# A two-part graph network: staging between layers in blocks, the root term as a tile of the edge loop, one semaphore per gather slot, the last norm fused

## The chip, the cores and the metric

One core of one Trainium2 chip. The time is microseconds (us) of the device for one execution. Engines: TensorE (PE, its weight loads PEld), VectorE (DVE), ScalarE (ACT), GpSimd (POOL), and SyncE (SP), which here only issues DMAs.

## The reference, cut to what matters

3125 nodes of 256 features, 53125 edges sorted by destination. A first part (attention over the edges, then a layer norm) gives x1. The second part has five layers over the same edges:

```
deg = 1 + number of edges that leave a node;  dinv = deg ** -0.5;  h = x1
for l in range(5):
    xl  = h @ W[l] + b[l]
    ee  = edge_attr @ We[l] + be[l]
    msg = dinv[src] * dinv[dst] * relu(xl[src] + ee)
    agg = sum of msg over the edges of each dst
    conv = agg + relu(xl + root[l]) / deg
    hbn = (conv - mean) * rsqrt(var + eps) * gamma[l] + beta[l]   # mean, var over the nodes
    if l < 4: hbn = relu(hbn)
    h = hbn + h
out = layernorm(x1 + h)                                           # over the features
```

## The kernel before, in words

Features lie on partitions (two halves `a` of 128) and nodes along the row in `hT` (h), `acc` (conv) and `x1T` (x1). The change leaves the first part as it is, except that the edges' transposed attributes are now written in sorted order; it concerns the two last blocks, from L1020 to L1296.

A layer has a staging and an edge loop. In the staging (25 tiles of 128 nodes, and one of padding) ScalarE copies a tile of `hT` (L1089), TensorE multiplies it by W (L1044, four matmul instructions a tile), VectorE adds the bias (L1127), SyncE stores the rows to `gcn_table` in HBM (L1020), TensorE turns the rows back (L1054), ScalarE makes relu(xl + root) (L1096) and VectorE writes it, times dinv, into `acc` (L1134).

The edge loop takes 416 tiles of 128 edges, 26 rounds (`k`) of 16 slots (`c`). The edges are cut in 16 chunks, and slot c takes the k-th tile of chunk c. For each tile GpSimd gathers the rows of the 128 sources by an indirect DMA into slot c of `xg` (helper `gathers`, L210), TensorE makes the edge term from `attr_in` (L1064), VectorE makes a one-hot matrix of the destinations (L1147) and the sum of row and edge term (L1151), ScalarE the relu (L1105), TensorE sums over the destinations (L1074), and VectorE adds that to a window of 128 columns of `acc` (L1167). The gathers of four slots count one semaphore `cxg_in[g]`; VectorE copies four columns of indices for the next round into `idx` when a group is used up (L220), and GpSimd waits for them before each group. SyncE loads attributes in groups of four tiles (L1027). Each engine runs its own list in a loop written by `pipelined`, in which a stage that leads by m works m tiles ahead; semaphores are the only order between engines.

After the loop VectorE multiplies each half by dinv (L1184), takes the moments (L1188, L1192), ScalarE the root (L1111), VectorE scale and shift (L1197 to L1200), ScalarE applies them to a whole half (L1114), and VectorE adds relu of it to `hT` (L1204), the first half at once and the second in blocks; the next staging begins after the first of these blocks. After the last layer a block of its own adds `x1T` (GpSimd, L1233), turns tiles (L1244), takes moments (L1265, L1270), root (L1255) and inverse (L1275), and VectorE writes the rows (L1281), which SyncE stores (L1292).

```
NC, KT = 16, 26          # slots of a round, rounds
NT, NTILE = 416, 26      # edge tiles, node tiles with the one of padding
pipelined(pe,  [(3, edge_term), (0, sums)])
pipelined(dve, [(2, add_rows), (0, load_bases), (0, add)])
```

## Time and profile before

| | us |
|---|---|
| median of 3 runs | 4347.27 (4345.19 to 4352.08) |
| span of the profiled execution | 4341.2 |
| PE, DVE, ACT, POOL busy | 3300.4, 3067.6, 1840.1, 2910.8 |
| granted TensorE clock, mean | 0.951 |

The profiled execution's own time is its span; the median lies 6.1 us above it. A span runs from the first to the last instruction of the program. In the rows below L12 is line 12 of the kernel; "idle before" is the time in which that engine stood still just before these instructions, with what ended it. Times without a unit are us, the mean, minimum, median and maximum of one instruction are ns. The clock is a share of 2.4 GHz.

### The profile page before, as it was taken

Reading aid. Unit: us, or ns where it says so; the run is one execution under the profiler, and the core shown is the slowest. Engines: PE = TensorE matmul, PEld = TensorE weight load, DVE = VectorE, ACT = ScalarE, POOL = GpSimd, SP = SyncE. Lnnn points to the kernel's source line nnn. Section 1 sums busy time; section 2 is a strip of 40 time slices with the busy share of each in tenths; the row PEclk is TensorE's granted clock in tenths of the full one; section 3 lists DMA queues with packets and bytes.
Section 4 is the critical chain, followed back from the end, with each engine's and each line's share of the span. In section 5 each row is a group of like instructions: output and inputs, shape, how many; then the busy total and the mean of one; then the engine's idle time right before and its main releaser. Section 6 shows DMA issues by size and latency. Waiting matters only on the chain. (4 is left out here: it accounts for less than half of the span.)

```text
span 4341.2 us, 106325 instructions
## 1 busy us (share of the span) xinstructions
PE 3300.4 (76%) x21755; PEld 2649.1 (61%) x21755; DVE 3067.6 (71%) x10262; ACT 1840.1 (42%) x4408; POOL 2910.8 (67%) x3005
## 2 busy tenths in 40 slices
PE   5899994888887777767777767777677777677775
PEld 4898883555556666546666556566566666565663
DVE  3666667777776777776777777777767777777777
ACT  3344443555544443434344344344434334443433
POOL 1777764777753777746777737777367777377774
PEclk8899997999988999989999989999899999899997
DMA  5677663666652555535555535555355554355552
GB/s 153 209 208 208 205 176 102 190 194 196 193 162 74 155 156 154 155 100 153 155 156 155 152 99 156 155 156 154 95 156 155 156 155 143 106 156 155 156 154 88
DMA packets 387496, 668.04 MB, mean 154 GB/s; under 512 B 73118, under 2 KB 213228, under 8 KB 387321
## 3 DMA queue, kind: packets, MB, share of 16 engines
q0 software_dynamic: 140960, 385.28, 30.4%
q1 hardware_dynamic: 230681, 254.24, 19.3%
q10 hardware_dynamic: 15808, 28.06, 1.7%
q14 instruction: 38, 0.31, 0.0%
q8 instruction: 9, 0.15, 0.0%
HBM read 609.56 MB, written 57.74 MB: 154 GB/s over the span
## 5 line engine op out<-in xcount | busy, mean ns | idle before, releaser
L210 POOL DMA_INDIRECT xg<-gcn_table,idx x2080 | 2001.0, 962 | 931.0 <-issue 492.4
L1074 PE MATMUL ps<-S,ring_b 128*128 128x128 f32 x8320 | 1350.0, 285 | 638.3 <-ACT ring_b L1105 633.1
L1074 PEld LDWEIGHTS ps<-S,ring_b 128*128 128x128 f32 x8320 | 1137.3, 191 | 1052.7 <-ACT ring_b L1105 511.2
L1105 ACT ACTIVATE ring_b<-ring_a,dinv_src 128x256 f32<-128x256 f32 x2080 | 1057.4, 508 | 1617.8 <-DVE ring_a L1151 1617.6
L1151 DVE TENSOR_TENSOR ring_a<-ps,xg 128x256 f32<-128x256 f32 x2080 | 874.5, 420 | 614.0 <-DMA xg<-gcn_table,idx 569.5
L1064 PE MATMUL ps<-conv,attr_in 128*128 x4160 | 1254.6, 384 | 15.1 <-DMA attr_in<-attr_T 15.1
L1167 DVE TENSOR_TENSOR acc<-acc,ps 128x256 f32 x2080 | 862.8, 415 | 157.4 <-PE ps L1074 157.0
L1064 PEld LDWEIGHTS ps<-conv,attr_in 128*128 128x128 f32 x4160 | 640.6, 194 | 18.6 <-issue 16.2
L1147 DVE TENSOR_SCALAR S<-iota_f,dst_rel 128x128 f32<-128x128 f32 x2080 | 631.5, 304 | 0.3 <-issue 0.2
L210 POOL DMA_INDIRECT xg<-xl_table,idx x416 | 435.9, 1048 | 171.6 <-issue 112.5
L210 POOL DMA_INDIRECT xg<-x_l_rows,idx x416 | 400.9, 964 | 168.6 <-issue 113.7
L805 PE MATMUL ps<-S,ring_a 128*128 128x128 f32 x1664 | 302.7, 308 | 94.9 <-ACT S L836 40.8
L805 PEld LDWEIGHTS ps<-S,ring_a 128*128 128x128 f32 x1664 | 233.7, 203 | 170.4 <-issue 100.6
L559 PE MATMUL ps<-conv,acc 128*128 128x128 f32 x1664 | 302.7, 277 | 0.0
L557 PE MATMUL ps<-ident,xg 128*128 128x128 f32 x832 | 233.9, 281 | 48.6 <-DMA xg<-x_l_rows,idx 41.1
L559 PEld LDWEIGHTS ps<-conv,acc 128*128 128x128 f32 x1664 | 259.7, 196 | 0.0
L609 DVE TENSOR_TENSOR ring_a<-ps,fifths 128x256 f32<-128x256 f32 x416 | 175.3, 422 | 108.4 <-ACT fifths L596 106.5
L855 DVE TENSOR_TENSOR ring_a<-xg,ex_g 128x256 f32<-128x256 f32 x416 | 171.8, 413 | 112.1 <-DMA xg<-xl_table,idx 108.7
L591 ACT CAST conv<-ps 128x128 f32<-128x128 bf16 x416 | 110.7, 266 | 317.2 <-PE ps L547 313.4
L570 PEld LDWEIGHTS ps<-att_w,ring_a 128*128 128x128 f32 x1664 | 220.5, 193 | 0.0
L1044 PE MATMUL ps<-conv,fifths 128*128 x520 | 140.4, 398 | 95.9 <-ACT fifths L1089 95.9
L570 PE MATMUL ps<-att_w,ring_a 128*128 128x8 f32 x1664 | 213.2, 237 | 0.0
(183 smaller groups left out, 3100.5 us busy)
## 6 DMA issues: line engine op xcount, KB each, us to landing
attr_in<-attr_T SPq DMA_DIRECT2D x520, 256.0 KB
acc<-xr_table SPq DMA_DIRECT2D x416, 128.0 KB
xg<-gcn_table,idx POOLq DMA_INDIRECT x2080
attr_T<-attr_out ACTq DMA_DIRECT2D x104, 256.0 KB
attr_in<-in_edge_attr SPq DMA_DIRECT2D x78, 256.0 KB
gcn_table<-stage SPq DMA_DIRECT2D x130, 128.0 KB, 1.7
xg<-x_l_rows,idx POOLq DMA_INDIRECT x416
xg<-xl_table,idx POOLq DMA_INDIRECT x416
```

The source lines that it names most:

```text
L210: pool.indirect_dma_start(xg[:, c, 0:width], None, table, bass.IndirectOffsetOnAxis(ap=idx[:, c:c + 1], axis=0)).then_inc(arrived[g], 16)
L557: nc.tensor.matmul(o[:, a * P:a * P + P], xg[:, c, a * P:a * P + P], ident[:], start=True, stop=False, is_transpose=True)
L559: last = nc.tensor.matmul(o[:, a * P:a * P + P], xr_ring[:, c, a * P:a * P + P], ST_a[:, c % S_RING, :], start=False, stop=True)
L570: last = nc.tensor.matmul(ps[6 + c // 8][:, c * H:c * H + H], ring_a[:, c % RING, a * P:a * P + P], att_w[:, a, :], start=(a == 0), stop=( ...
L609: nc.vector.tensor_tensor(ring_a[:, c % RING, :], ps[2 + c % RING][:, 0:D], fifths[:, c % RING, :], ALU.max).then_inc(alk_ready, 1)
L805: nc.tensor.matmul(o[:, a * P:a * P + P], ring_a[:, c % RING, a * P:a * P + P], S[:, c % RING, :], start=True, stop=True)
L1064: nc.tensor.matmul(ps[c % RING][:, 0:D], attr_in[:, c // G, c % G, :], We_all[:, ds(l, 1), :].rearrange("p i n -> p (i n)"), start=True, s ...
L1074: last = nc.tensor.matmul(o[:, a * P:a * P + P], ring_b[:, c % RING, a * P:a * P + P], S[:, c % RING, :], start=True, stop=True)
L1105: nc.scalar.activation(ring_b[:, c % RING, :], ring_a[:, c % RING, :], ACT.Relu, scale=dinv_src[:, ds(k * NC + c, 1)]).then_inc(c_msg, 1)
L1147: nc.vector.tensor_scalar(S[:, c % RING, :], iota_f[:], dst_rel[:, ds(k * NC + c, 1)], None, ALU.is_equal)
L1151: nc.vector.tensor_tensor(ring_a[:, c % RING, :], ps[c % RING][:, 0:D], xg[:, c, 0:D], ALU.add).then_inc(c_sum, 1)
L1167: nc.vector.tensor_tensor(to, to, halves(RING + c % RING, P), ALU.add).then_inc(c_acc, 1)
```

## The change

Between the layers the normalized block of 512 columns is the unit: each has its own update of `hT`, semaphores count per block and half, and TensorE reads `hT` itself, without a copy. Mean and variance come from a product with sum on VectorE and a square with sum on ScalarE. The root term is no longer computed in the staging: the stored row tile is loaded back within the edge loop, once a round, and added as a 17th tile. The padding tile is gone. The edge tiles of the layers are taken in sorted order; their indices, destinations and factors are copied once into that order (`in_order`), and the five layers are written out, on GpSimd with each of the 2080 gathers. Each gather slot has its own semaphore, and a gather waits for the row add that frees its slot. The last norm is no block of its own: TensorE adds `acc` and `x1T + hT` in PSUM by products with the identity, and ScalarE writes the rows.

```diff
@@ indices and gathers
-            with pool.Fori(0, KT) as k:
-                for g in range(NG):
-                    for c in range(g * G, g * G + G):
-                        if c == g * G:
-                            wait_apart(pool, idx_ready, (layer * (KT + 1) + k) * NG + g + 1)
-                        pool.indirect_dma_start(xg[:, c, 0:width], None, table,
-                                                bass.IndirectOffsetOnAxis(ap=idx[:, c:c + 1], axis=0)
-                                                ).then_inc(arrived[g], 16)
...
+                for l in range(L):
+                    if l > 0:
+                        for a in range(HALVES):
+                            pool.wait_ge(bn_update[a], l * NBLOCK)
+                    nc.gpsimd.memset(acc[:], 0.0).then_inc(acc_zero, 1)
+                    if l == L - 1:
+                        for j in range(NBLOCK):
+                            for a in range(HALVES):
+                                to = x1T[:, a, block_cols(j)]
+                                nc.gpsimd.tensor_tensor(to, to, hT[:, a, block_cols(j)], ALU.add).then_inc(x1_added, 1)
+                    for q in range(RING):
+                        pool.wait_ge(t_out[q], 16 * (l + 1) * stores(q))
+                    for t in range(NT):
+                        c = t % NC
+                        if t >= NC:
+                            pool.wait_ge(c_sum, of(l * NT + t - NC))
+                        pool.indirect_dma_start(xg[:, c, 0:D], None, gcn_table,
+                                                bass.IndirectOffsetOnAxis(ap=src_s[:, t:t + 1], axis=0)
+                                                ).then_inc(cxg_in[c], 16)
@@ DVE, end of the block before the layers
+                def in_order(to, columns):
+                    return nc.vector.tensor_copy(to.rearrange("p (c k) -> p c k", c=NC),
+                                                 columns.rearrange("p (k c) -> p c k", c=NC))
+                in_order(src_s, src_idx[:, 0:NT])
+                in_order(dst_s, dst_rel[:])
+                in_order(dinv_s, dinv_src[:])
+                in_order(base_s, base_i[:])
+                nc.vector.tensor_tensor(be_rows, root_b, be_rows, ALU.subtract)
@@ SP
+                for l in range(L):
+                    for g in range(NG):
+                        attrs(l, 0, g)
+                    for i in range(NROW):
+                        q = i % RING
+                        sp.wait_ge(t_row, l * NROW + i + 1)
+                        sp.dma_start(gcn_table[tile_cols(i), :], rows_out[:, q, :]).then_inc(t_out[q], 16)
...
+                    sp.dma_start(root_in, gcn_table[tile_cols(0), :]).then_inc(r_in, 16)
+                    with sp.Fori(0, KT - 2) as k:
+                        for g in range(NG):
+                            attrs(l, k + 1, g)
+                            if g == 2:
+                                root_rows(l, k + 1)
@@ PE, staging
+                    for a in range(HALVES):
+                        for i in range(BANKS):
+                            updated(i, a)
+                            part(i, a)
+                    for i in range(BANKS, NROW):
+                        pe.wait_ge(t_row, l * NROW + i - BANKS + 1)
                         for a in range(HALVES):
+                            updated(i, a)
+                            part(i, a)
@@ PE, edge loop
+                        pe.wait_ge(c_sum, reuse(n))
-                        o = ps[RING + c % RING]
+                        o = ps[RING + c % 2]
+                    def root_sums(k, c):
+                        if c == 10 and not (isinstance(k, int) and k >= NROW):
+                            pe.wait_ge(r_msg, l * NROW + k + 1)
+                            for a in range(HALVES):
+                                last = nc.tensor.matmul(ps[6][:, a * P:a * P + P], root_msg[:, a * P:a * P + P], ident[:],
+                                                        start=True, stop=True)
+                            last.then_inc(r_mm, 1)
+                    pipelined(pe, [(3, edge_term), (0, sums), (0, root_sums)])
@@ PE, last norm
+                for i in range(NROW):
+                    if i >= BANKS:
+                        pe.wait_ge(f_row, i - BANKS + 1)
+                    for a in range(HALVES):
+                        if i % 4 == 0:
+                            pe.wait_ge(bn_norm[a], (L - 1) * NBLOCK + i // 4 + 1)
+                            pe.wait_ge(x1_added, HALVES * (i // 4) + a + 1)
+                        o = ps[i % BANKS][:, a * P:a * P + P]
+                        nc.tensor.matmul(o, acc[:, a, tile_cols(i)], ident[:], start=True, stop=False)
+                        last = nc.tensor.matmul(o, x1T[:, a, tile_cols(i)], ident[:], start=False, stop=True)
+                    last.then_inc(f_T, 1)
@@ ACT
                     for a in range(HALVES):
+                        act.wait_ge(bn_mean, HALVES * l + a + 1)
+                        nc.scalar.activation(junk, acc[:, a, 0:N], ACT.Square, bias=bn(a, NEG_MEAN),
+                                             accum_out=bn(a, SQ)).then_inc(bn_sq, 1)
+                        act.wait_ge(bn_sq, HALVES * l + a + 1)
+                        nc.scalar.activation(bn(a, SD), bn(a, SQ), ACT.Sqrt, scale=1.0 / N, bias=eps[:]).then_inc(bn_sd, 1)
...
+                    for j in range(EARLY):
+                        norm(1, j)
+                    for j in range(EARLY, NBLOCK):
...
+                        norm(0, j)
+                        norm(1, j)
+                for group in row_groups():
...
+                    for i in group:
+                        if i >= RING:
+                            act.wait_ge(f_out[i % RING], 16 * (i // RING))
+                        nc.scalar.activation(rows_out[:, i % RING, :], ps[i % BANKS][:, 0:D], ACT.Identity,
+                                             scale=row_rs[:, i:i + 1], bias=row_nm[:, i:i + 1]).then_inc(f_row, 1)
@@ DVE, staging
+                    if l > 0:
+                        for a in range(HALVES):
+                            for j in range(EARLY):
+                                update(a, j)
+                    for j in range(NBLOCK):
+                        tiles_j = range(4 * j, min(NROW, 4 * j + 4))
+                        for i in tiles_j:
+                            if l > 0 and j + EARLY < NBLOCK and i % 2 == 0:
+                                update(i // 2 % 2, j + EARLY)
+                            rows(i)
@@ DVE, edge loop
-                        dve.wait_ge(cxg_in[g], 16 * G * ((l) * KT + k + 1))
+                        dve.wait_ge(cxg_in[c], cxg_before[c] + 16 * (l * KT + k + 1))
-                        if c % G == G - 1:
-                            next_indices(k, g, cidx_ready)
-                        dve.wait_ge(c_acc, of(n - 1))
+                        dve.wait_ge(c_acc, of(n - 1, 2))
+                    def root(k, c):
...
+                        if c == 6:
+                            dve.wait_ge(r_in, 16 * (l * NROW + k + 1))
+                            nc.vector.tensor_tensor(root_sum, root_in, root_all[:, l, :], ALU.add).then_inc(r_sum, 1)
+                        if c == 12:
+                            dve.wait_ge(r_mm, l * NROW + k + 1)
+                            dve.wait_ge(c_acc, of((l * KT + k) * NC + c, 2))
+                            to = acc[:, :, ds(k * P, P)]
+                            nc.vector.tensor_tensor(to, to, halves(6, P), ALU.add).then_inc(r_acc, 1)
+                            dve.wait_ge(r_acc, l * NROW + k + 1)
@@ DVE, normalization
-                        link(nc.vector.tensor_tensor(acc[:, a, :], acc[:, a, :], dinv_b[:, 0:NP], ALU.mult))
+                        z = acc[:, a, 0:N]
+                        nc.vector.tensor_tensor_reduce(out=z, in0=z, in1=dinv_b[:, 0:N], scale=1.0, scalar=0.0,
+                                                       op0=ALU.mult, op1=ALU.add, accum_out=bn(a, SUM)).then_inc(bn_total, 1)
...
                     total(0)
-                    moments(0)
                     total(1)
                     scales(0)
-                    moments(1)
+                    for j in range(EARLY):
+                        to = acc[:, 0, block_cols(j)]
+                        nc.vector.tensor_scalar(to, to, bn(0, SCALE), bn(0, SHIFT), ALU.mult, ALU.add
+                                                ).then_inc(bn_norm[0], 1)
                     scales(1)
```

## Rows read from the trace of the kernel before

**Rows 1.** The page's first line; one stretch of an edge loop: busy time, clock, DMA.
```profile
span 4341.2 us, 106325 instructions
2100.00:2200.00 100.00, 76.51 (x479) 61.11 (x480) 72.37 (x258) 40.42 (x80) 75.96 (x79) 1.00 0.52 156
```

**Rows 2.** Grouped lines (busy us, mean ns; idle before); single lines (min/median/max ns).
```profile
L210 POOL DMA_INDIRECT xg<-gcn_table,idx x2080 | 2001.0, 962 | 931.0 <-issue 492.4 <-DVE idx L216 298.3 <-DVE idx L220 140.2
L1151 DVE TENSOR_TENSOR ring_a<-ps,xg 128x256 f32<-128x256 f32 x2080 | 874.5, 420 | 614.0 <-DMA xg<-gcn_table,idx 569.5 <-PE ps L1064 40.3
...
L210 POOL DMA_INDIRECT xg<-gcn_table,idx x2080: 952/957/1065, 1385.1 to 4275.5; - x190
...
L1147 DVE TENSOR_SCALAR S<-iota_f,dst_rel x2080: 271/283/519, 1384.4 to 4282.0; 128x128 f32<-128x128 f32 x190
```

**Rows 3.** Timeline of GpSimd, first and last gathers of loops: start, us, idle before.
```profile
1385.10 0.98 POOL L210 DMA_INDIRECT xg<-gcn_table,idx  x1 [40.57 <-DVE idx L216]
...
1910.77 0.96 POOL L210 DMA_INDIRECT xg<-gcn_table,idx  x1 [0.31 <-issue]
...
1976.07 0.95 POOL L210 DMA_INDIRECT xg<-gcn_table,idx  x1 [64.35 <-DVE idx L216]
...
3749.76 0.96 POOL L210 DMA_INDIRECT xg<-gcn_table,idx  x1 [65.48 <-DVE idx L216]
...
4275.51 0.96 POOL L210 DMA_INDIRECT xg<-gcn_table,idx  x1 [0.30 <-issue]
```

**Rows 4.** Timeline, end of the first edge loop, VectorE.
```profile
1914.47 0.42 DVE L1151 TENSOR_TENSOR ring_a<-ps,xg 128x256 f32<-128x256 f32 x1 [2.29 <-DMA xg<-gcn_table,idx]
...
1917.05 0.42 DVE L1151 TENSOR_TENSOR ring_a<-ps,xg 128x256 f32<-128x256 f32 x1
...
1919.52 3.62 DVE L1184 TENSOR_TENSOR acc<-acc,dinv_b 128x3328 f32<-128x3328 f32 x1
```

**Rows 5.** Timeline, normalization after it.
```profile
1923.18 3.77 DVE L1188 BATCH_NORM_STATS2 stats<-acc 128x6 f32<-128x512 f32 x7
...
1927.32 3.56 DVE L1184 TENSOR_TENSOR acc<-acc,dinv_b 128x3328 f32<-128x3328 f32 x1
...
1932.02 2.99 ACT L1114 ACTIVATE acc<-acc,small 128x3125 f32<-128x3125 f32 x1 [4.29 <-DVE small L1200]
...
1937.43 7.63 DVE L1204 SCALAR_TENSOR_TENSOR hT<-acc,floor_l,hT 128x3125 f32<-128x3125 f32 x8
```

**Rows 6.** Timeline, TensorE in the second layer's staging.
```profile
1942.45 4.71 PE L1044 MATMUL ps<-conv,fifths 128*128 x12 [23.52 <-ACT fifths L1089]
1947.00 0.38 PE L1054 MATMUL ps<-ident,stage 128*128 128x128 f32 x2
1947.21 1.03 PE L1044 MATMUL ps<-conv,fifths 128*128 x4
1948.08 0.38 PE L1054 MATMUL ps<-ident,stage 128*128 128x128 f32 x2
```

**Rows 7.** Timeline, VectorE at the end of that staging.
```profile
1972.60 0.42 DVE L1127 TENSOR_TENSOR stage<-ps,conv 128x256 f32<-128x256 f32 x1
...
1975.13 0.39 DVE L216 COPY idx<-src_idx 128x4 int32<-128x4 int32 x4 [0.44 <-DMA gcn_table<-stage]
```

**Rows 8.** Grouped lines of GpSimd.
```profile
L947 POOL TENSOR_TENSOR acc<-acc,hT (+1 forms) x13 | 16.5, 1267 | 18.6 <-DVE acc L988 18.6
...
L692 POOL MEMSET acc<- 128x6656 f32 x1 | 5.7, 5652 | 9.6 <-POOLq L528 9.6
```

**Rows 9.** Stretches as in rows 1: a staging, the final stage.
```profile
1946.20:1973.00 26.80, 26.33 (x147) 22.45 (x145) 19.20 (x48) 21.36 (x69) 0.00 (x0) 1.00 0.35 119
4312.00:4336.00 24.00, 16.28 (x50) 7.23 (x50) 22.74 (x100) 7.36 (x25) 15.52 (x24) 0.50 0.34 116
```

**Rows 10.** Timeline, start of the layers' block, last rows.
```profile
1352.65 1.32 ACT L1089 COPY fifths<-hT 128x256 f32<-128x256 f32 x4 [0.62 <-PEq L885]
...
4335.49 1.03 DVE L1281 TENSOR_SCALAR stage<-ps,small 128x256 f32<-128x256 f32 x2
```

More of the change, by code:

```diff
@@ L232, in program @@
         gt_out = [ring_sem(f"gt_out{q}", 48) for q in range(2)]
-        aidx_ready, axg_in = sem("aidx_ready"), [sem(f"axg_in{g}") for g in range(NG)]
+        aidx_ready, axg_in = sem("aidx_ready"), [sem(f"xg_in{g}") for g in range(NG)]
         axr_in = [sem(f"axr_in{c}") for c in range(NC)]
@@ new lines, in _, with part, updated @@
+                for l in range(L):
+                    def part(i, a):
+                        last = nc.tensor.matmul(ps[i % BANKS][:, 0:D], hT[:, a, tile_cols(i)], W_all[:, HALVES * l + a, :],
+                                                start=(a == 0), stop=(a == HALVES - 1))
+                        if a == HALVES - 1:
+                            last.then_inc(t_mm, 1)
+                    def updated(i, a):
+                        if l > 0 and i % 4 == 0:
+                            pe.wait_ge(bn_update[a], (l - 1) * NBLOCK + i // 4 + 1)
+                    for a in range(HALVES):
[4 more added lines that the diff above has]
+                        pe.wait_ge(t_row, l * NROW + i - BANKS + 1)
+                        for a in range(HALVES):
+                            updated(i, a)
+                            part(i, a)
+                    pe.wait_ge(t_row, (l + 1) * NROW)
@@ new lines, in _ @@
+                    pipelined(pe, [(3, edge_term), (0, sums), (0, root_sums)])
+                for i in range(NROW):
+                    if i >= BANKS:
[8 more added lines that the diff above has]
+                    last.then_inc(f_T, 1)
@@ new lines, in ahead, with root_message @@
+                    def ahead(k, c):
+                        pass
+                    def root_message(k, c):
+                        if c == 8 and not (isinstance(k, int) and k >= NROW):
+                            wait_apart(act, r_sum, l * NROW + k + 1)
+                            nc.scalar.activation(root_msg, root_sum, ACT.Relu,
+                                                 scale=dinv_n[:, ds(k, 1)]).then_inc(r_msg, 1)
+                    pipelined(act, [(1, ahead), (0, message), (0, root_message)])
@@ new lines, in _, with rows, update @@
+                for l in range(L):
+                    def rows(i):
+                        q = i % RING
+                        dve.wait_ge(t_mm, l * NROW + i + 1)
+                        if l * stores(q) + i // RING > 0:
+                            dve.wait_ge(t_out[q], 16 * (l * stores(q) + i // RING))
+                        nc.vector.tensor_tensor(rows_out[:, q, :], ps[i % BANKS][:, 0:D], b_all[:, l, :],
+                                                ALU.add).then_inc(t_row, 1)
+                    def update(a, j):
+                        to = hT[:, a, block_cols(j)]
+                        dve.wait_ge(bn_norm[a], (l - 1) * NBLOCK + j + 1)
+                        nc.vector.scalar_tensor_tensor(to, acc[:, a, block_cols(j)], 0.0, to,
+                                                       ALU.max, ALU.add).then_inc(bn_update[a], 1)
+                    if l > 0:
+                        for a in range(HALVES):
[7 more added lines that the diff above has]
+                            rows(i)
@@ L1299 @@
+                for group in row_groups():
+                    for i in group:
+                        statistics(i)
+                        if i > group[0]:
+                            aggregate(i - 1)
+                    aggregate(group[-1])
+                    factors(group)
 _INS = ["x", "src", "dst", "edge_attr_128", "edge_weight", "L0_gnn_W_l", "L0_gnn_b_l", "L0_gnn_W_r", "L0_gnn_b_r",
```

326 lines of the change are left out of this document (117 added, 209 removed).

## The prediction, made before the change was run

> **What bounds the kernel now.** I read the page first: a span of 4341.2 us, and a window inside an edge loop [rows 1]. In 100 us of that loop TensorE, VectorE and GpSimd are each busy for 72 to 77 us, so busy time names nobody. The grouped lines decide [rows 2]: GpSimd's gather is busy 962 ns and idle 931.0 us before 2080 of them. Of that idle time 298.3 us lie at the starts of the layers (VectorE's first indices); the other 632.7 us over 2075 steps are 0.305 us each, always the same. So a gather starts every 0.96 + 0.305 = 1.27 us, whatever the others do, while VectorE waits for its landing (569.5 us idle before the row add). Inside an edge loop the gather's own issue is the bound.
>
> The timeline of GpSimd alone gives the budget [rows 3]. A loop is 415 steps from first to last gather: 1385.10 to 1910.77, 525.7 us; the other four are alike within 0.2, together 2628.9. The rest is time without a gather: 65.3 us between the first and the second loop (1910.77 to 1976.07), 65.0 and 64.8 at the next two, 66.4 before the last (65.48 of idle time and the gather's own 0.96), and 65.7 from the last gather to the end (4275.51 to 4341.2). The layers' block begins at 1352.65 [rows 10] and its first gather is at 1385.10, 32.4 later. 1352.7 + 32.4 + 2628.9 + 65.3 + 65.0 + 64.8 + 66.4 + 65.7 = 4341.2. The change can gain in these gaps, and in the loops only what makes a gather start earlier.
>
> **The loops' pace.** The index copies go (520, on VectorE), each gather reads its own column of the sorted index tile, and each now waits for its own slot's consumer. What queues behind that wait is every later gather. It would cost if the consumer were late: a row lands 3.7 us after its gather starts (1910.77 to 1914.47 [rows 3, 4]), three steps, and the slot is asked for 16 steps later; so it has long been free. As an instruction the wait is not dearer: today every fourth gather waits, and the idle time put down to that is the common 0.3. Bounds: the median gather plus 0.305 is 1.262, the loop's mean step is 525.7 / 415 = 1.267; if the excess goes away it is -2.0 a loop. Upwards the longest gather is 1065 ns against 957 [rows 2], +0.108 a step. I take -1.4 a loop, near the median to which most steps belong: **-7**.
>
> The root term adds per round of 16 tiles (25 of 26 rounds) two VectorE passes of 0.42 (as the row add), one ScalarE pass, four matmuls and one 128 KB load. VectorE is busy 72.4 of 100 us [rows 1], so of 20.2 us a round it has 5.6 free, and needs 0.84 plus two short waits. Behind these waits stand the row adds of later tiles, but each result is asked for two to six tiles after it was set going. The load stands in SP's queue between attribute loads made a whole round ahead. Two PSUM banks instead of four for the sums: the add two tiles back is done before the next message arrives in a paced stream. Cost 0; without VectorE's slack it would be 25 x 0.84 = 21 us a layer. The sorted order moves no bytes more.
>
> **The end of a loop.** Today the last group of four waits for its last gather, and four tiles run off: first row add at 1914.47, the last at 1917.05, normalization at 1919.52 [rows 4]. With a semaphore per slot only one tile is left: 3.7 + (1919.52 - 1917.05) = 6.2 us after the last gather's start, instead of 8.75. -2.6 at each of five. I call the new moment T.
>
> **Between layers.** Now, from 1919.52: product, statistics, product, small steps, statistics, small steps, apply; updates of 7.63 us [rows 5]; TensorE starts at 1942.45 [rows 6], 22.9 after; gather at 1976.07, 56.5 after.
> Afterwards: (1) a product with sum over 3125 columns: 3.56 for 3328 [rows 5] makes 3.4, with the small negation 3.7; twice, 7.4. (2) ScalarE squares the second half: 2.99, the price of its apply over as many columns [rows 5]: 10.4. (3) Its root and hand-over, an estimate of 0.4, and three small steps, 0.95 (four took 1.14, from the product's end at 1930.88 to the apply at 1932.02 [rows 5]): 11.8. (4) The first update of 512 columns: 7.63 us covered 6250 columns, so 0.63; TensorE starts at T + 12.5. The other half's chain, and early blocks on VectorE, lie under ScalarE's second square.
> (5) TensorE has 25 tiles x 4 matmuls. The first 12 took from 1942.45 to 1947.0, 4.6 us, at the lower clock at first; later four take 1948.08 - 1947.21 = 0.87 [rows 6]. So 4.6 + 88 x 0.2175 = 23.7: done at T + 36.2. The pace of 1.09 a tile falls to 0.87, because the transposes of the rows leave. VectorE has from T + 18 on 25 row passes of 0.42 and some 9 updates of 0.63, 16.2 at most, in 18 us: hidden, by little. ScalarE applies blocks at about 0.6 each, faster than they are asked for.
> (6) The last row pass began at 1972.60 and its store had landed at 1975.13; the gather came 0.94 after that, of which the index copy goes [rows 7, 3]: 2.53 + 0.7 = 3.2. First gather at T + 39.4. GpSimd's clearing of the sums, 5.65 [rows 8], starts after the last update (about T + 30.7) and ends at T + 36.4: hidden by 3 us.
> A gap is then 6.2 + 39.4 = 45.6. Against 65.3, 65.0 and 64.8: **-58.3**.
> Before the last layer GpSimd also adds twelve full and two short blocks of the residual, ahead of the gathers in its queue: 12 x 1.2 (1.267 for 512 columns [rows 8]) + 0.6 = 15.5, to T + 52, gather at T + 52.7: gap 58.9 against 66.4: **-7.5**. Here 13 us of the gain are given back, which moving them would recover.
> First staging: no update, TensorE warm: 100 x 0.2175 = 21.8, + 3.2 = 25.0 against 32.4: **-7.4**. The copies in order and the root rows (some 4 us of VectorE) lie under a tail in which it idles.
>
> **The end.** Same 6.2 to T; TensorE starts at T + 12.6. A tile is now 8 matmuls of 128 columns; at half the width 0.109 each, 0.87 a tile, 25 tiles 21.8, and 2 more for the slow start: T + 36.4. ScalarE finishes the blocks at about T + 20, then makes rows in groups of four (0.3 + 0.6 waiting + 4 x 0.5 = 2.9 against TensorE's 3.5) and closes about T + 40. From the last row's end (4336.5) to the last instruction are 4.7 [rows 10]. 6.2 + 40 + 4.7 = 50.9 against 65.7: **-14.8**.
>
> **Sum.** -7 - 58.3 - 7.5 - 7.4 - 14.8 = -95.0: span 4246.2. The runs' median, 4347.27, stands 6.1 above the profiled span; with it 4252.3.
>
> Unknown prices. The product with sum: not below the plain product (same columns); above, product and statistics one after the other, 3.56 + 3.77, so +3.9 twice in five layers, +39. I take the plain one, the nearest row. Square with sum: 2.99 up to 4 (+5 in all). Early blocks: hidden either way.
>
> **Rivals.**
> A. *TensorE stays at the lower clock in the final stage.* For it: today 4312 to 4336 run wholly at 0.50 of the clock [rows 9], 1.2 GHz. Against: there it waits between pairs; the dense staging went to 1.00 [rows 9] after 3.8 us. Price 25 x 0.87 - 2 = 20: 4272. In the stagings too, 91 x 0.21 = 19 each, four times: 4350, no gain.
> B. *The chain of normalization is dearer* (the sum pass at 7.3): 4291.
> C. *The slower side: the loops fall into step and each gather meets VectorE's one-hot.* Tiles no longer run in bursts of four, so the phase between a gather and the 283 ns comparison is the same for long stretches. Today one comparison reaches 519 and one gather 1065 [rows 2], so they do meet. If every gather pays 0.108, +225: 4252 + 225 + 7 = 4484. It decides the sign from 95 / 2080 = 46 ns a gather. Against: the median gather is 957 of a least 952. And by the landing at 3.7 us, the comparison would fall about 0.6 us into a gather, not on its start.
> The Trainium skill (SBUF — State Buffer, Who interferes with whom) says that a scalar-tensor comparison may run in a mode that locks the ports GpSimd shares, and that descriptor writing then waits till it ends. By it a locked step could be dearer by up to the 0.28 us of the comparison, 583 us in all. The trace's median of 957 says that most gathers escape, though they overlap one.
> D. *The per-slot semaphores do not shorten the tail* since the last landing, not the group, sets it: +13, 4265; and the slot waits do nothing at all.
>
> **Chances.** Forecast 0.60 (with D in its own range, 4236 to 4275). Chain or final stage dearer (A, B, between 4275 and 4335) 0.23. No gain (all of A) 0.04. Slower (C) 0.07. Better than 4236, 0.06. Range for 8 in 10: 4230 to 4305. A change of 0.2%, 8.7 us, is what can be told from none: faster 0.88, same 0.04, slower 0.08.
>
> **What would show it.** Gather starts 1.262 apart; last gather to first product 6.2; first product to TensorE 12.5, to the next gather 39.4 (52.7 before the last layer); four staging matmuls every 0.87; clock 1.00 in the final stage; last gather to end 51. Wrong if a gather's mean passes 1.27, or VectorE, not TensorE, paces the staging, or the product with sum takes 7.

## The result, and the profile after

The median of four runs is 4222.8 us (4222.3 to 4237.2), against 4347.9 before in the same session: a ratio of 0.9724, 95% interval 0.9706 to 0.9741, or 125 us less. The forecast was 4252, with a range of 4230 to 4305: faster, as forecast, but 29 us beyond its value and 7 beyond its range.

The profiled execution is the one of 4237.2 us, the slowest of the four. In the lines of this kernel `bwd_max` is the name of the memory in which the sorted indices, destinations and factors lie. The first line of the page, the stretch that answers to [rows 1], and the gather's group and single durations, which answer to [rows 2]:

```profile
span 4235.5 us, 104508 instructions
2100.00:2200.00 100.00, 87.34 (x500) 62.40 (x498) 78.19 (x250) 43.17 (x85) 75.63 (x81) 1.00 0.54 162
L1087 POOL DMA_INDIRECT xg<-gcn_table,bwd_max x2080 | 1979.7, 952 | 659.3 <-issue 430.5 <-DVE ring_a L1241 202.1 <-DMA gcn_table<-stage 26.5
...
L1087 POOL DMA_INDIRECT xg<-gcn_table,bwd_max x2080: 942/949/1202, 1381.1 to 4184.2; - x190
...
L1237 DVE TENSOR_SCALAR S<-iota_f,bwd_max x2080: 272/281/1274, 1379.0 to 4186.6; 128x128 f32<-128x128 f32 x190
```

TensorE and VectorE are busier in the same 100 us (87 and 78 against 77 and 72). The root tile is only a part of that: without it (noroot, below) they are busy for 85.6 and 75.3 us; what makes the rest is not shown. GpSimd still issues one gather after the other. But the gather itself is shorter: 949 ns in the median against 957. The gathers of the two first stages, whose own code is the same in both kernels, went from 954 to 949 too. This was in no step of the prediction.

Starts of gathers on GpSimd's timeline, as in [rows 3]: the end of the first loop with the second loop's first gather, and the same before the last layer:

```profile
1902.60 0.95 POOL L1087 DMA_INDIRECT xg<-gcn_table,bwd_max  x1 [0.30 <-issue]
1939.93 5.65 POOL L1075 MEMSET acc<- 128x6656 f32 x1 [36.38 <-DVE hT L1220]
1947.49 0.95 POOL L1087 DMA_INDIRECT xg<-gcn_table,bwd_max  x1 [1.92 <-DMA gcn_table<-stage]
...
3604.05 0.95 POOL L1087 DMA_INDIRECT xg<-gcn_table,bwd_max  x1 [0.30 <-issue]
3642.67 5.64 POOL L1075 MEMSET acc<- 128x6656 f32 x1 [37.67 <-DVE hT L1220]
3648.28 14.14 POOL L1080 TENSOR_TENSOR x1T<-x1T,hT 128x512 f32<-128x512 f32 x14
3662.57 0.97 POOL L1087 DMA_INDIRECT xg<-gcn_table,bwd_max  x1
```

The three gaps between layers are 44.9, 46.7 and 45.5 us, the one before the last layer 58.5, the last gather to the end 51.3: together 246.9, forecast 246.6, before 327.2. The loops take 521.5, 520.9, 522.5, 521.1 and 521.7, together 2607.6 against 2628.9 [rows 3]. The first layer's gather starts at 1381.1 instead of 1385.1. So this execution's 105.7 us are 80.3 in the gaps, 21.3 in the loops and 4.0 ahead of the first layer. From here on T is the start of VectorE's first product after a loop.

The first gap from T to TensorE, VectorE, ScalarE and TensorE (answers to [rows 5] and [rows 6]):

```profile
1906.74 0.42 DVE L1241 TENSOR_TENSOR ring_a<-ps,xg 128x256 f32<-128x256 f32 x1 [1.61 <-DMA xg<-gcn_table,bwd_max]
1909.59 3.42 DVE L1277 CUSTOM_DVE_ANT_0 acc<-acc,dinv_b 128x3125 f32<-128x3125 f32 x1
1912.93 0.08 DVE L1277 DVE_READ_ACCUMULATOR2_ANT bn_s<- 128x1 f32 x1
1913.12 3.41 DVE L1277 CUSTOM_DVE_ANT_0 acc<-acc,dinv_b 128x3125 f32<-128x3125 f32 x1
1913.24 2.90 ACT L1175 ACTIVATE xg<-acc,bn_s 128x3125 f32<-128x3125 f32 x1 [5.47 <-DVE bn_s L1280]
1916.04 0.19 ACT L1175 ACTIVATION_READ_ACCUMULATOR xg<-acc,bn_s 128x1 f32 x1
1917.28 1.00 DVE L1300 TENSOR_SCALAR acc<-acc,bn_s 128x512 f32<-128x512 f32 x2
1920.76 3.10 DVE L1220 SCALAR_TENSOR_TENSOR hT<-acc,hT 128x512 f32<-128x512 f32 x5
1921.50 3.68 PE L1095 MATMUL ps<-conv,hT 128*128 128x256 f32 x8 [12.50 <-DVE hT L1220]
```

The last row add (1906.74) starts 4.1 us after the last gather; then come its sums, and T at 1909.59. TensorE starts at T + 11.9. The clock in that staging, in the columns of [rows 9]:

```profile
1921.50:1926.00 4.50, 4.50 (x13) 3.73 (x14) 2.36 (x4) 4.50 (x8) 0.00 (x0) 0.62 0.00 0
1926.00:1945.00 19.00, 19.00 (x89) 16.41 (x87) 13.43 (x33) 2.56 (x5) 5.07 (x1) 1.00 0.48 159
```

### The profile page after: what moved, and what is told of

Its sections match the earlier page's. It is cut to its first block, busy times and chain, and to the rows that moved or that the text cites. A ratio compares the mean times of both kernels' runs of the same rounds, so it can differ in the third digit from the quotient of the medians.

```text
span 4235.5 us, 104508 instructions
## 1 busy us (share of the span) xinstructions
PE 3521.6 (83%) x22125; PEld 2677.0 (63%) x22125; DVE 3095.1 (73%) x9761; ACT 1826.7 (43%) x4220; POOL 2916.1 (69%) x2999
## 4 chain that ended last, share of the span: by engine, by line
DMA 25%; POOL 14%; issue 10%; DVE 9%; PE 5%; DVEq 4%; ACT 1%; ACTq 0%; POOLq 0%; SPq 0%
DMA xg<-gcn_table,bwd_max 24%; POOL xg L1087 13%; DVE ring_a L1241 4%; PE ps L1095 2%; DVEq L190 2%; DVE acc L1255 2%; PE ps L1128 1%; DVE S L1237 1%; DVE acc L1277 1%; ACT ring_b L1159 1%; PE ps L1119 1%; DVEq L1255 0%; DVEq L1237 0%; ACT xg L1175 0%; DMA gcn_table<-stage 0%
## 5 line engine op out<-in xcount | busy, mean ns | idle before, releaser
L1087 POOL DMA_INDIRECT xg<-gcn_table,bwd_max x2080 | 1979.7, 952 | 659.3 <-issue 430.5
L1159 ACT ACTIVATE ring_b<-ring_a,bwd_max 128x256 f32<-128x256 f32 x2080 | 1056.7, 508 | 1610.9 <-DVE ring_a L1241 1606.4
L1128 PE MATMUL ps<-S,ring_b 128*128 128x128 f32 x8320 | 1428.0, 295 | 387.6 <-ACT ring_b L1159 266.5
L1128 PEld LDWEIGHTS ps<-S,ring_b 128*128 128x128 f32 x8320 | 1112.7, 191 | 1004.8 <-ACT ring_b L1159 726.5
L1119 PE MATMUL ps<-conv,attr_in 128*128 128x256 f32 x4160 | 1260.0, 385 | 2.6 <-DVE stage L1214 2.6
L1255 DVE TENSOR_TENSOR acc<-acc,ps 128x256 f32 x2080 | 857.7, 412 | 157.7 <-PE ps L1128 152.5
L1237 DVE TENSOR_SCALAR S<-iota_f,bwd_max 128x128 f32<-128x128 f32 x2080 | 634.9, 305 | 27.6 <-DVE acc L1267 11.5
L859 DVE TENSOR_TENSOR acc<-acc,ps 128x256 f32 x416 | 170.6, 410 | 50.8 <-PE ps L797 43.9
```

Of the source, the lines that this page charges most:

```text
L1087: pool.indirect_dma_start(xg[:, c, 0:D], None, gcn_table, bass.IndirectOffsetOnAxis(ap=src_s[:, t:t + 1], axis=0)).then_inc(cxg_in[c], 16)
L1119: nc.tensor.matmul(ps[c % RING][:, 0:D], attr_in[:, c // G, c % G, :], We_all[:, l, :], start=True, stop=True).then_inc(c_ee, 1)
L1128: last = nc.tensor.matmul(o[:, a * P:a * P + P], ring_b[:, c % RING, a * P:a * P + P], S[:, c % RING, :], start=True, stop=True)
L1159: nc.scalar.activation(ring_b[:, c % RING, :], ring_a[:, c % RING, :], ACT.Relu, scale=dinv_s[:, ds(k * NC + c, 1)]).then_inc(c_msg, 1)
L1237: nc.vector.tensor_scalar(S[:, c % RING, :], iota_f[:], dst_s[:, ds(k * NC + c, 1)], None, ALU.is_equal)
L1255: nc.vector.tensor_tensor(to, to, halves(RING + c % 2, P), ALU.add).then_inc(c_acc, 1)
```

## The experiments

Each kernel is compared with the kernel before in runs of its own session (medians there from 4342 to 4355). The medians of the kernel before differ by up to 12 us between sessions, and the executions of one kernel in one session by 2 to 23. So kernels of different sessions are compared by their ratios to the kernel before, given with a 95% interval, and durations and gaps are read from the profiled execution.

**e_before**, the kernel before once more, as the measure of repetition.

> The kernel before, unchanged, on the chip that also runs the changed one. Open: the changed kernel's edge loops were 521.5 us where 525.7 had been, 1.254 us a step instead of 1.262, and the gathers of its untouched first stages were also shorter (949 ns against 954). Theory 1 (the step is the change's doing, at least in part): here the untouched stages show the same gather as the changed kernel on this chip, and the layers' loops stay above it: median step 1.262 against 1.254, loops 4 us longer each. Theory 2 (the execution's own pace): both kernels have the same median step on the same chip, and only the odd long steps differ: loops at most 2 us apart. Time 4348, span 6 us or less below it.

4347.0 us, ratio 1.0001 (0.9992 to 1.0010). Its gathers are 957 (first stages) and 960 ns. One execution differs from another by a step of 3 ns, over all 2912 gathers 9 us; that is smaller than the difference between the kernels before and after (5 to 8 ns), but not by much.

**e_after**, the changed kernel once more.

> The changed kernel, unchanged. Its profiled execution took 4237.2 us, the three others 4222.3 to 4222.9: 14 us that lie in that one execution. Theory 1: they lie in the untouched first part (its second attention stage began 9 us later than in the profile of before), so a profile of a 4222 us execution shows the layers' gaps as before (45, 46, 46, 58, 51 us) and the first layer's first gather some 10 us earlier. Theory 2: they lie in the loops or the gaps of the layers. Time 4222, the profile may be of either kind.

4223.8 us, 0.9715 (0.9702 to 0.9729). Gathers of 946 ns in all stages, loops of 519.7 to 521.2, gaps 45.5, 48.2, 46.5, 56.4 and 50.3. The gaps repeat (246.9 in sum, as before), and the gathers are short again: 11 and 14 ns under those of e_before, on the same chip. The layers' gathers of e_before and of e_after, min/median/max in ns:

```profile
L210 POOL DMA_INDIRECT xg<-gcn_table,idx x2080: 953/960/1062, 1388.6 to 4284.7; - x190
L1087 POOL DMA_INDIRECT xg<-gcn_table,bwd_max x2080: 942/946/1195, 1377.0 to 4176.0; - x190
```

This span (4226.3) is 9.2 us shorter than the first one of the same kernel: 4.1 ahead of the first layer, 5.1 in the loops, whose steps are 3 ns shorter, and nothing in the gaps. So each of the two theories has a half.

**x1_late** moves the residual's additions behind the last layer's gathers:

```diff
                                                 ).then_inc(cxg_in[c], 16)
+                    if l == L - 1:
...
+                                nc.gpsimd.tensor_tensor(to, to, hT[:, a, block_cols(j)], ALU.add)
```

> The 14 additions of the residual are moved behind the last layer's gathers in GpSimd's queue. By the prediction's working they delay these gathers by 13 us, and behind the gathers they end 16 us after the last one starts, before TensorE asks for the later blocks: the gap before the last layer falls from 58.5 to 45.5, the end stays 51: -13 us, 4210. Rival: behind the gathers they stand beside VectorE's two products with sum, which have two operands in SBUF; if these block each other the end grows by up to 2 x 3.4 = 7 us and the gain is 6 us only.

4245.9 us, 0.9768 (0.9755 to 0.9781): 22 us more than the kernel after, where 13 less were expected. The gap before the last layer did shrink, to 44.7. But the end grew from 50.3 to 63.4, and every gather was long again: 957 and 960 ns. The timeline of all engines where the last loop ends:

```profile
4189.54 0.96 POOL L1082 DMA_INDIRECT xg<-gcn_table,bwd_max  x1 [0.30 <-issue]
4190.51 14.13 POOL L1089 TENSOR_TENSOR x1T<-x1T,hT 128x512 f32<-128x512 f32 x14
4190.56 13.67 DVE L1237 TENSOR_SCALAR S<-iota_f,bwd_max 128x128 f32<-128x128 f32 x1
4204.66 0.51 ACT L1159 ACTIVATE ring_b<-ring_a,bwd_max 128x256 f32<-128x256 f32 x1 [13.74 <-DVE ring_a L1241]
4207.89 3.42 DVE L1277 CUSTOM_DVE_ANT_0 acc<-acc,dinv_b 128x3125 f32<-128x3125 f32 x1
```

VectorE's one-hot, 0.28 us elsewhere, starts 50 ns after the first addition and ends when all but the short ones of the series are done: the loop's last tiles stand behind 14 us of additions. The Trainium skill (SBUF — State Buffer, Who interferes with whom) says that a tensor-scalar operation may claim the ports that both engines share, and that whoever comes second blocks fully. The trace agrees, and shows more: the block outlasted not one addition but the whole series but for its end.

**x1_early** puts the same additions ahead of the clearing, each behind the update of its own block:

```diff
+                                pool.wait_ge(bn_update[a], (l - 1) * NBLOCK + j + 1)
                                 nc.gpsimd.tensor_tensor(to, to, hT[:, a, block_cols(j)], ALU.add).then_inc(x1_added, 1)
```

> The same additions go ahead of the clearing of the sums, each as soon as its block is updated, while GpSimd would idle. Theory: the first can start at T + 12.6, they follow the updates, the last ends about 1.3 us after the last update, the clearing is 1 us later and still ends before the stores have landed: gap before the last layer 45.5 to 46.5, -12 us, 4211. Rival: GpSimd's additions read SBUF while VectorE updates with two operands in SBUF; each waits for the other, VectorE (16 of 18 us used in that stretch) becomes the pace of the staging, and 14 x 0.6 to 1.2 us come back: -0 to -5 us.

4202.9 us, 0.9681 (0.9666 to 0.9695). The gap before the last layer is 45.8 instead of 56.4 to 58.5; the other four are as in the kernel after. The gap accounts for 11 to 13 us, as forecast. The medians differ by 21, the ratios by 0.34%, 15 us; what is over is not in the gaps (the first layer began 11 us earlier in this execution), and why is open. The two engines slow each other, seen on both:

```profile
3603.11 1.65 POOL L1077 TENSOR_TENSOR x1T<-x1T,hT 128x512 f32<-128x512 f32 x1 [18.03 <-DVE hT L1221]
3605.38 15.02 POOL L1077 TENSOR_TENSOR x1T<-x1T,hT 128x512 f32<-128x512 f32 x10 [0.63 <-DVE hT L1221]
...
3623.28 5.65 POOL L1081 MEMSET acc<- 128x6656 f32 x1
```
```profile
3610.78 1.10 DVE L1221 SCALAR_TENSOR_TENSOR hT<-acc,hT 128x512 f32<-128x512 f32 x1
3611.80 0.74 DVE L1215 TENSOR_TENSOR stage<-ps,conv 128x256 f32<-128x256 f32 x2
...
3619.20 1.75 DVE L1221 SCALAR_TENSOR_TENSOR hT<-acc,hT 128x512 f32<-128x512 f32 x1
```

An addition takes 1.5 us instead of 1.18, and most of VectorE's updates 0.9 to 1.75 instead of 0.68; the row passes, with one input in PSUM, are not slower. The staging has slack for it.

**before_direct** is the kernel before with the new indices: one own column per gather, written out, no index copies; GpSimd waits before each group of four for the last row add of its slots.

```diff
-                    gathers(pool, gcn_table, D, cidx_ready, cxg_in, l)
+                        pool.indirect_dma_start(xg[:, c, 0:D], None, gcn_table,
+                                                bass.IndirectOffsetOnAxis(ap=src_idx[:, t:t + 1], axis=0)
```

> The kernel before; in the layers each gather reads its own column of the index tile, its 2080 gathers are written out, the index copies on VectorE are gone, and a group of four waits for the last row add of its slots. Groups of four on one semaphore stay. Open: profiled gathers last 954 to 960 ns in the kernel before and in x1_late, 946 to 949 in the changed kernel and in x1_early, and this in the untouched first stages as well. Theory 1 (the copies and the loop's code cost the layers' gathers something of their own): here the layers' gathers are no longer 3 ns above those of the first stages, the odd steps above the median go from 1.5 to 0.5 us a loop: -2 us a layer, -10 us. Theory 2 (the length of a gather goes with the built program or its load, not with this part): the layers' gathers stay 3 ns above the first stages' or all stages change together by 8 to 11 ns, up to -30 us or nothing.

4342.8 us, 0.9992 (0.9983 to 1.0002). Loops of 523.8 to 524.3 with gathers of 957 ns as before: an excess of 0.4 to 1.0 over 415 median steps instead of 2.0. So the index copies were worth 1.3 us a loop (0.8 against e_before; forecast 1.4), and neither they nor the written-out form shortens a gather.

**grouped** is the kernel after with a wait for all four slots at each group's start:

```diff
+                        if c % G == 0:
+                            for s in range(c, c + G):
+                                dve.wait_ge(cxg_in[s], cxg_before[s] + 16 * (l * KT + k + 1))
```

> The changed kernel; VectorE waits at every fourth tile for all four slots of the group, as before the change. Theory: only the tail of a loop changes: from the last gather to the product with sum 8.7 instead of 7.0 us (four tiles run off instead of what is left), +1.7 to 2.6 a layer, +8 to 13 us, 4234; the gathers keep their pace. Rival: the burst of four also brings back the longer gathers, +3 ns x 2080 = 6 us more.

4233.6 us, 0.9751 (0.9735 to 0.9767), 10 over e_after. From the last gather to T now 8.7, 8.7, 8.7, 8.9 and 9.5 us instead of 7.0, 6.3, 6.5, 7.9 and 6.2. The per-slot semaphore shortens the tail by 2 us; rival D is out.

**noroot** is the kernel after without the root tile and its load in the edge loop.

```diff
-                    pipelined(dve, [(2, add_rows), (0, load_bases), (0, add), (0, root)])
+                    pipelined(dve, [(2, add_rows), (0, load_bases), (0, add)])
```

> The changed kernel without the root term: the 25 loads, VectorE passes, relus and products in the edge loop are left out, so the output lacks relu(xl + root) / deg. Theory (the root tile is hidden): the same time within 4 us, gathers 1.254 apart as before. Rival (VectorE's waits for it delay the row adds and these the slots or the last tile): up to 0.84 us a round, -21 us a layer.

4213.7 us, 0.9698 (0.9681 to 0.9716). The loops take 519.3 to 519.7, an excess of 0.1 to 0.5 instead of 0.4 to 2.1. The root tile costs about 1 us a loop and not nothing; the medians of this kernel and e_after differ by 10, with intervals of the ratios that overlap, so between 4 and 10 it stays open. What falls away in the excess is mostly single long gathers: of the 2080, those more than 60 ns above the median are 69 in the kernel before, 8 in before_direct, 37 in the kernel after and 10 in noroot. The root tile does not explain the shorter median.

**early_warm** is x1_early with six products into an unused PSUM bank, as soon as a mean is known:

```diff
+                    pe.wait_ge(bn_mean, HALVES * (l + 1))
+                    for _ in range(6):
+                        nc.tensor.matmul(ps[7][:, 0:D], ident[:], W_all[:, 0, :], start=True, stop=True)
```

> x1_early (4203 us) and, at the end of each layer, six products of 256 columns into an unused PSUM bank on TensorE while VectorE and ScalarE normalize. Theory: they take some 4.5 us up to T + 12, so TensorE's clock is at 1.00 when the staging starts, and 100 matmuls take 21.8 instead of 23.5 us: -1.8 in four stagings and -3 in the final stage: -10 us, 4193. Rival: VectorE's row passes and updates (16 to 18 us after the first tile is ready) take over as the pace, or the stores' landings: -0 to -4 us.

4198.3 us, 0.9662 (0.9649 to 0.9675): the lowest median of this study, though its interval overlaps that of x1_early. The medians differ by 5 us and the ratios by 8, where 10 were expected. The gaps are 42.5, 42.8, 42.5, 43.6 and 49.8. TensorE's timeline, and the clock:

```profile
1912.77 4.71 PE L1145 MATMUL ps<-conv,ident 128*128 128x256 f32 x12 [7.77 <-DVE bn_s L1285]
1917.49 21.85 PE L1096 MATMUL ps<-conv,hT 128*128 128x256 f32 x100
```
```profile
1912.70:1917.50 4.80, 4.71 (x13) 3.54 (x13) 2.76 (x11) 4.04 (x5) 0.00 (x0) 0.60 0.00 0
1917.50:1939.40 21.90, 21.84 (x100) 18.93 (x100) 15.80 (x38) 7.06 (x12) 5.39 (x1) 1.00 0.42 139
```

Now the extra products run at the lower clock, and the staging's 100 matmuls take 21.85 us instead of 23.54, wholly at 1.00. The gap shrinks by 3 us, 1.3 more than TensorE's time; where these come from is not shown. In the five gaps together it is 12 us.

**What shortens the gathers.** Long ones were seen in e_before, before_direct and x1_late, short ones in e_after, x1_early, grouped and noroot. The chip does not decide it: e_before and x1_late, which are long, ran on the same one as e_after and x1_early, which are short. The long ones have in common that GpSimd's list ends with additions (in the kernel before the last norm's, L1233, in x1_late the residual's); the short ones end with a gather. Four kernels test that, first two that change the end of the list alone. **end_add** is x1_early with a last instruction, **before_end_gather** the kernel before with one:

```diff
+                nc.gpsimd.tensor_tensor(attr_out[:, 0, 0:32], attr_out[:, 0, 0:32], attr_out[:, 1, 0:32], ALU.add)
```
```diff
                 pipelined(pool, [(0, tile)], NT_OUT, BANKS)
+                pool.indirect_dma_start(attr_out[:, 0, 0:D], None, gcn_table, ...).then_inc(last_in, 16)
+                pool.wait_ge(last_in, 16)
```

> x1_early and one addition of 32 columns on GpSimd as its very last instruction, behind the last gather. Open: in all stages a gather lasts 946 ns in the changed kernel, grouped, noroot, x1_early, early_warm (all of whose GpSimd lists end in gathers) and 954 to 960 ns in the kernel before, before_direct and x1_late (whose lists end in additions behind the last gather). Theory 1: what GpSimd's list ends with sets the length of all its gathers: here they are 957 ns in the first stages and 960 in the layers, some +33 us against x1_early, 4235. Theory 2: the length goes with something else (the load of the program, an execution): 946 stays, 4203.

> The kernel before and one more gather as GpSimd's last instruction, in the last block, beside the norm. Theory 1: all its gathers fall to 946 ns; the loops shorten by 4 to 5 us each and the first two stages by some 10 us together: -30 us, 4315. Theory 2: no change, 4346.

end_add: 4240.0 us, 0.9734 (0.9718 to 0.9751), 37 more than x1_early by medians, which are of different sessions; by the ratios it is 0.53%, 23 us. before_end_gather: 4324.5, 0.9931 (0.9915 to 0.9948), 30 less than the kernel before in the same session, by an instruction more. The gathers of the layers and of the first two stages, min/median/max, of end_add:

```profile
L1088 POOL DMA_INDIRECT xg<-gcn_table,bwd_max x2080: 942/960/1203, 1379.9 to 4186.9; - x190
L202 POOL DMA_INDIRECT xg<-x_l_rows,idx x416: 950/957/1472, 113.0 to 639.1; - x139
```

and of before_end_gather:

```profile
L210 POOL DMA_INDIRECT xg<-gcn_table,idx x2080: 942/946/1052, 1382.8 to 4253.4; - x190
L210 POOL DMA_INDIRECT xg<-x_l_rows,idx x416: 942/946/1652, 114.5 to 638.8; - x139
```

11 ns over 2912 gathers are 32 us, about the measured 30. The first of them run four milliseconds ahead of the instruction that was added. In end_add the last layer's gathers alone are short:

```profile
L1088 POOL DMA_INDIRECT xg<-gcn_table,bwd_max x416: 942/949/1196, 3665.2 to 4186.9; - x139
```

**late_end_gather** is x1_late with such a gather as last instruction, and **unsorted** the kernel after with indices, destinations and factors in the old order; the attributes stay in sorted order, so they meet other edges.

> x1_late and one more gather behind its additions, as GpSimd's last instruction. Theory 1 (the last instruction counts): gathers of 946 ns, -30 us against x1_late (4246) and still its 13 us of stalled tail: 4215. Theory 2 (additions anywhere behind the layers' gathers count, or another cause): gathers stay at 957 and 960, 4246.

> The changed kernel with the indices, destinations and factors left in the old order, tiles of 16 chunks in turn; only the edge attributes then belong to other edges, so the output differs. Theory (the order moves no work): 4224 within 4 us, loops of 520 to 521 us. Rival (in sorted order neighbouring tiles add into the same columns, and the rows of VectorE's adds wait for each other; or the excess over the common step comes from it): -1 us a loop or more without the order.

late_end_gather: 4234.0 us, 0.9721 (0.9704 to 0.9738), against 0.9768: 20 us less by the ratios, where 30 were expected. Its gathers are 949 ns, not 946, and from the last gather of the layers to T it still takes 18.3 us. unsorted: 4231.3 us, 0.9715 (0.9699 to 0.9731), the ratio of e_after, with 949 ns and loops of 520.7 to 522.1. The order of the edges moves nothing that can be seen.

Three controls: **before_gather_ahead** (the same gather, but ahead of the last block's additions), **start_add** (x1_early with the same addition ahead of the layers) and **end_memset** (x1_early with a memset of 32 columns last).

> The kernel before with the same extra gather as in before_end_gather, but ahead of the last block's additions, so that GpSimd's list still ends with an addition. If the last instruction counts: gathers of 954 to 960 ns and no change, 4347 (up to 3 us more for the gather itself). If one more gather anywhere counts (another length of the list, another count of descriptors): 946 to 949 ns and -30 us as there.

> x1_early with end_add's extra addition of 32 columns ahead of the layers, not at the end. If the last instruction counts: gathers of 946 to 949 ns, 4203. If an extra addition counts wherever it stands: 957 and 960 as in end_add, 4237.

> x1_early with a memset of 32 columns as GpSimd's last instruction. If only a gather at the end keeps the gathers short: 957 and 960 ns, some 4237. If it is the addition (an instruction that reads two operands) that makes them long: 946 to 949 ns, 4203.

The layers' gathers of the three, in this order:

```profile
L210 POOL DMA_INDIRECT xg<-gcn_table,idx x2080: 951/957/1062, 1392.9 to 4282.0; - x190
L1089 POOL DMA_INDIRECT xg<-gcn_table,bwd_max x2080: 942/946/1201, 1364.6 to 4146.6; - x190
L1088 POOL DMA_INDIRECT xg<-gcn_table,bwd_max x2080: 942/946/1198, 1370.4 to 4151.0; - x190
```

before_gather_ahead: 4350.6 us, 1.0012 (1.0002 to 1.0023), 953 and 957 ns: no gain, so it is the gather's place at the end and not the gather. start_add: 4207.6 us, 0.9700 (0.9680 to 0.9720), 946 ns: an addition elsewhere does no harm. end_memset: 4206.3 us, 0.9688 (0.9672 to 0.9704), 946 ns: a memset at the end does none either.

## Why the prediction missed: its steps held in the gaps, and the gathers' length was not among them

- **The bound** (one gather after the other, the rest of the time in gaps) held: GpSimd is idle 0.30 us between gathers, and what was taken out of the gaps came off the total.
- **The end of a loop**: forecast 6.2 us from the last gather to T, measured 7.0, 6.3, 6.5, 7.9 and 6.2. Right within 0.6 in the mean; grouped confirms its cause. What is over lies mostly in the landing: the last row add starts 4.1, 4.0, 4.1, 5.5 and 3.8 us after the last gather, where the prediction had 3.7.
- **The chain of normalization**: product with sum 3.42 us and 0.08 for its accumulator (forecast 3.4), square with sum 2.90 and 0.19 (forecast 2.99), TensorE at T + 11.9 (forecast 12.5). Rival B is out.
- **The staging**: 100 matmuls in 23.54 us (forecast 23.7), gather at T + 37.9, 40.3 and 39.0 (forecast 39.4). The store waits and the clearing lie beside it as forecast; the clearing ended at 1945.6 with the gather at 1947.5.
- **Before the last layer**: 14.14 us of additions, gap 58.5 (forecast 58.9); x1_early recovers them. The prediction's 12 x 1.2 + 0.6 is 15.0 and not its 15.5. That the gap came out so close is partly luck: its tail was 1.7 us longer than forecast, and the rest, T + 50.6 instead of T + 52.7, 2.1 shorter.
- **The first staging**: the gap from the second stage's last gather to the first layer's fell from 121.6 to 110.1, 11.5 (forecast 7.4); from e_before to e_after it fell by 7.0 only, so its excess over the forecast is not sure.
- **The end**: 51.3 (forecast 50.9). Rival A did not come: the clock is 0.65 on average from 4205 to 4210 and 1.00 from 4210 to 4228, ten us after the stage's first product and six after the one (4202.47) from which TensorE worked without a pause. The rows of before, at 0.50 throughout [rows 9], were of a stage that waited between pairs. TensorE at the higher clock from 4208.5:

```profile
4198.73 0.80 PE L1150 MATMUL ps<-ident,acc 128*128 128x128 f32 x2 [8.88 <-DVE acc L1300]
4208.18 0.53 PE L1151 MATMUL ps<-ident,x1T 128*128 128x128 f32 x2
4208.55 0.39 PE L1150 MATMUL ps<-ident,acc 128*128 128x128 f32 x2
```
```profile
4205.00:4210.00 5.00, 5.00 (x32) 5.00 (x31) 1.88 (x9) 4.71 (x9) 0.00 (x0) 0.65 0.00 0
4210.00:4228.00 18.00, 17.47 (x157) 17.28 (x155) 11.93 (x52) 11.26 (x25) 0.00 (x0) 1.00 0.44 147
```

- **The loops' pace, "-7"**, is the step that failed: -21.3 in this execution, -29.7 from e_before to e_after. It took the gather's 957 ns as given and let only the excess over the median go. The index copies were sized about right (before_direct), and the root tile, put at nothing, took most of that back (noroot). What came on top is 8 ns a gather in this execution, 14 in e_after against e_before. The prediction treated the removal of GpSimd's last additions (the last norm's block) as a matter of the end alone. before_end_gather and end_add show that whether the list ends with an addition sets the length of every gather of the program (but for end_add's last layer), some 30 us, the two first stages included.
- **From span to median**: the prediction added 6.1 us, the distance of one execution to the median of others. The execution's own time lay only 1.7 above its span in the profile after (4237.2 and 4235.5). The rest is spread, and it fell the other way: the median lies 12.7 below this span. So the profiled execution shows 106 us of gain, the medians 125, and of the 29 us by which the forecast missed, 19 (6.1 and 12.7) are this distance and 11 lie in the span (105.7 against 95.0).
- **The same count on a pair that fits the medians**: the spans of e_before and e_after, taken on one chip, differ by 124.0. Of these 82.7 are in the gaps (forecast 80.6), 29.7 in the loops (forecast 7) and 11.6 ahead of the first layer (forecast 7.4; the first staging gave 7.0, and 11 ns over 832 gathers would be 9.2). So the loops are 23 of the 29 us, and 14 ns over the loops' 2075 steps are 29.1 of their 29.7.
- **Rival C**, the slower side, did not come. The one-hot's mean is 305 ns, and 304 before; a single one reaches 1274. Of the 2080 gathers 19 take more than 1100 ns, the longest 1202: too few to move a median. The long block of x1_late stands where GpSimd works without a pause.

Open: what in GpSimd carries the length of a gather, and from when. In end_add the last layer's gathers, which come right after the twelve large additions, are at 949 ns while the four layers before are at 960. One could think of a state that one execution leaves for the next and that other work on GpSimd renews; that is a guess, and a first execution by itself was not looked at. Against its second half speaks that 26 additions of 512 columns stand between the second stage and the first layer too, in end_add and in the kernel before, and the gathers behind them are 3 ns longer, not shorter (957 to 960, 954 to 957). Nor was anything but an addition, a gather and a memset tried as last instruction.

## What to carry to other kernels

Make the budget from the starts of the instruction that bounds the loop and forecast the gaps between its runs one by one; here five gaps came out within 1.1 us each, and within 0.3 in sum, since the errors cancelled. Look also at whether that instruction keeps its own length, and compare it in stages that the change does not touch: a few ns in thousands of gathers are tens of us. Work moved off the critical path onto GpSimd belongs beside an engine that has slack (x1_early), not beside VectorE's copies and comparisons at a loop's tail (x1_late).

## What the runs showed of the hardware that was not expected

- A gather of 128 rows takes 946 to 949 ns when GpSimd's list ends with a gather or a memset, and 953 to 960 when it ends with an addition, in every stage from the first on. All fifteen kernels run fall on one of these two sides; the one exception is end_add's last layer, at 949.
- A comparison on VectorE, 0.28 us by itself, took 13.67 us behind a series of 14 back-to-back additions on GpSimd that lasted 14.13.
- An update of 512 columns with both inputs in SBUF takes 0.9 to 1.75 us beside such additions instead of 0.68, and the addition 1.5 instead of 1.18 (x1_early).
- After a normalization (1904 to 1921.5) in which TensorE was busy for 2.6 of 17.5 us, the clock was 0.62 for the first 4.5 us of the staging; six more products ahead of it (early_warm) took 1.7 us off TensorE's time in a staging and 2.2 to 3.4 off the gap.
